# Late batches' activations rebuilt from the output buffer instead of stored and reloaded

### Which function is being tuned?

```python
x = x + tanh(g_xattn[0]) * xattn(layernorm(x), ctx, ctx, ...)
h = layernorm(x)                                  # 4096 rows x 512
scores = softmax(h @ router_w.T); topk_w, topk_idx = top_k(scores, 2)    # renormalized
g = einsum('th,ehi->tei', h, expert_gate); u = einsum('th,ehi->tei', h, expert_up)
y = einsum('tei,eih,te->th', silu(g) * u, expert_down, gates)
s = silu(h @ shared_gate) * (h @ shared_up) @ shared_down
x = x + tanh(g_ffn[0]) * (y + s)
```

### Which lines change?

`kept_x`, its stores in the first part, its loads in the late stage, the buffer `late_x2nT` and the events and waits that belong to them go. The mean and reciprocal deviation of each late batch are kept in slots of their own. The late stage normalizes each late tile from `base_out` on VectorE, turns it on TensorE into a bank that the turned products use too, copies the high part on ScalarE and subtracts for the low part on VectorE. The buffers are `xt` and `xtT` of the expert part. The two banks of `LT` are swapped.

```diff
-    kept_x = nc.dram_tensor("kept_x", (len(LATE), P, 2 * DC * S), F32).ap()
-        x2_mv = sb("x2_mv", [P, ST, 2])
+        x2_mv_all = sb("x2_mv_all", [P, 1 + len(LATE), ST, 2])
-        x2_rstd = sb("x2_rstd", [P, ST])
-        with nc.sbuf_tensor("late_x2nT", [P, 2, DC, S], F32R) as late_x2nT:
-            pass
+        x2_rstd_all = sb("x2_rstd_all", [P, 1 + len(LATE), ST])
-        LT = (bank[0], bank[1])
+        LT = (bank[1], bank[0])
...
# SyncE
-            def keep_x(b):
-                sp.wait_ge(x2lo_made.sem, x2lo_made.upto(b))
-                sp.dma_start(kept_x[LATE.index(b)], late_x[1].bitcast(F32)).then_inc(kept_x_out.sem, 16)
...
# GpSimd
-            load_late(0)
-            pool.wait_ge(gu_made.sem, gu_made.upto(TILES - 1))
-            load_late(1)
...
             for n in range(NT):
-                if n in LATE_LOADS:
-                    q = LATE_LOADS.index(n) + 2
-                    pool.wait_ge(late_gu.sem, late_gu.upto((q - 2) * ST + ST - 1))
-                    load_late(q)
                 gather(n)
# ScalarE
-                    act.wait_ge(kept_x_out.sem, kept_x_out.upto(LATE.index(b.n - 1)))
...
+            def late_x_hi(u):
+                act.wait_ge(late_x_turned.sem, late_x_turned.upto(u))
+                if u < 2:
+                    act.wait_ge(gu_made.sem, gu_made.upto(TILES - 2 + u))
+                else:
+                    act.wait_ge(late_gu.sem, late_gu.upto(u - 2))
+                k = (u + 1) % 2
+                s.copy(xtT[:, 0, k, :], LT[u % 2][:, :]).then_inc(late_xT_hi.sem, 1)
+
+            late_x_hi(0)
             expert_step(Item(0, TILES - 2), ahead2=False)
             expert_step(Item(0, TILES - 1), ahead2=False, ahead1=False)
             store_y(Item(0, TILES - 1))
+            late_x_hi(1)
...
                 late_round(u)
+                if u + 2 < LATE_TILES:
+                    late_x_hi(u + 2)
# TensorE
+            def late_turn_x(u):
+                pe.wait_ge(late_xn_made.sem, late_xn_made.upto(u))
+                if u < 2:
+                    pe.wait_ge(xt_lo_made.sem, xt_lo_made.upto(TILES - 2 + u))
+                else:
+                    pe.wait_ge(late_lo_made.sem, late_lo_made.upto(u - 2))
+                for c in range(DC):
+                    last = tr(LT[u % 2][:, c * P:(c + 1) * P], xt[:, u % 2, c * P:(c + 1) * P], ident[:, :])
+                last.then_inc(late_x_turned.sem, 1)
+
+            late_turn_x(0)
             for n in range(TILES - 2, TILES):
                 expert_step(Item(0, n), 0, 0, ahead2=False, ahead1=n + 1 < TILES)
...
-                if j == 0 and k == 0:
-                    pe.wait_ge(kept_x_in[q % 2].sem, kept_x_in[q % 2].upto(q // 2))
+                if k == 0:
+                    pe.wait_ge(late_xT_made.sem, late_xT_made.upto(u))
...
             def late_turn(u):
                 pe.wait_ge(late_act.sem, late_act.upto(u))
-                pe.wait_ge(late_lo_made.sem, late_lo_made.upto(u - 2))
+                pe.wait_ge(late_xT_made.sem, late_xT_made.upto(u))
...
+            late_turn_x(1)
             late_gate_up(0, 0)
...
                     late_gate_up(u + 1, 1)
+                if u + 2 < LATE_TILES:
+                    late_turn_x(u + 2)
                 late_down(u)
# VectorE
+            def late_norm(u):
+                if u < 2:
+                    dve.wait_ge(xt_turned.sem, xt_turned.upto(TILES - 1))
+                else:
+                    dve.wait_ge(late_x_turned.sem, late_x_turned.upto(u - 2))
+                n = LATE[u // ST] * ST + u % ST
+                v.tensor_scalar(xt[:, u % 2, :], base_out[:, n, :], x2_mv_all[:, 1 + u // ST, u % ST, 0:1],
+                                x2_rstd_all[:, 1 + u // ST, u % ST:u % ST + 1], ALU.subtract, ALU.mult
+                                ).then_inc(late_xn_made.sem, 1)
+
+            def late_xT_rest(u):
+                dve.wait_ge(late_xT_hi.sem, late_xT_hi.upto(u))
+                k = (u + 1) % 2
+                v.tensor_tensor(xtT[:, 1, k, :], LT[u % 2][:, :], xtT[:, 0, k, :], ALU.subtract
+                                ).then_inc(late_xT_made.sem, 1)
+
+            late_norm(0)
+            late_norm(1)
             expert_step(Item(0, TILES - 2), ahead2=False)
+            late_xT_rest(0)
             expert_step(Item(0, TILES - 1), ahead2=False, ahead1=False)
...
+            late_xT_rest(1)
             late_gate(0)
             late_up(0)
+            late_norm(2)
+            late_norm(3)
             for u, (some, more) in enumerate(((1, 2), (2, 2), (1, 2), (2, 2), (2, 2), (1, 2), (2, 2)), 1):
                 late_gate(u)
                 late_rest(u - 1)
+                if u + 1 < LATE_TILES:
+                    late_xT_rest(u + 1)
+                if u + 3 < LATE_TILES:
+                    late_norm(u + 3)
                 late_up(u)
                 combine(some)
                 late_sum(u - 1)
                 combine(more)
```

More of the change, by code:

```diff
@@ L51 @@
 YRING = 4
-LATE_LOADS = [9, 16]
 TRI = S + P
@@ L181, in flamingo_kernel, with x2_at @@
         x2_stat = sb("x2_stat", [P, ST, 6])
-        x2_mv = sb("x2_mv", [P, ST, 2])
+        x2_mv_all = sb("x2_mv_all", [P, 1 + len(LATE), ST, 2])
         x2_var = sb("x2_var", [P, ST])
-        x2_rstd = sb("x2_rstd", [P, ST])
-        with nc.sbuf_tensor("late_x2nT", [P, 2, DC, S], F32R) as late_x2nT:
-            pass
+        x2_rstd_all = sb("x2_rstd_all", [P, 1 + len(LATE), ST])
+        def x2_at(b):
+            return 1 + LATE.index(b) if b in LATE else 0
         x2n = sb("x2n", [P, 2, ST, D])
@@ L249, in flamingo_kernel @@
                 for k in range(YRING)]
-        late_xT = [late_x2nT, x2nT]
-        late_x = [of[:, :, :, :].rearrange("p h c s -> p (h c s)") for of in late_xT]
         def late_w(k, part, c):
@@ L371, in flamingo_kernel @@
         kept_w_in = event("kept_w_in", 16)
-        kept_x_out = event("kept_x_out", 16)
-        kept_x_in = [event(f"kept_x_in{k}", 16) for k in range(2)]
+        late_xn_made = event("late_xn_made")
+        late_x_turned = event("late_x_turned")
+        late_xT_hi = event("late_xT_hi")
+        late_xT_made = event("late_xT_made")
         y_got = [event(f"y_got{k}", 16 * TOPK) for k in range(YRING)]
@@ L455, in _ @@
                 load_next(Item(0, b), more=b + 2 < B)
[L456 to L460, removed]
             def load_tile(n, k):
@@ L589, in x2_stats @@
             def x2_stats(b):
-                rstd(b, x2_var_made, x2_var, x2_rstd, x2_rstd_made)
+                rstd(b, x2_var_made, x2_var, x2_rstd_all[:, x2_at(b.n)], x2_rstd_made)
             def load_first(e):
@@ L918, in _ @@
             s.copy(w_ring[:, 0, 0, :], stage[0]).then_inc(expert0_hi_in.sem, 1)
-            act.wait_ge(kept_x_out.sem, kept_x_out.upto(len(LATE) - 1))
             act.wait_ge(tables_made.sem, tables_made.upto(0))
@@ L1335, in late_gate_up @@
             def late_gate_up(u, k):
-                q, j = u // ST, u % ST
                 if u == 0 and k == 0:
@@ L1346, in late_gate_up @@
                     for p, (w_part, x_part) in enumerate(PARTS):
-                        last = mm(LG[u % 2][k][:, :], late_xT[q % 2][:, x_part, c, j * P:(j + 1) * P],
+                        last = mm(LG[u % 2][k][:, :], xtT[:, x_part, (u + 1) % 2, c * P:(c + 1) * P],
                                   late_w(k, w_part, c), start=(c + p == 0), stop=(c == DC - 1 and p == 2))
@@ L1537, in x2_stats @@
                     v.bn_stats(x2_stat[:, j, :], base_tile(b, j)).then_inc(post_step.sem, 1)
+                x2_mv = x2_mv_all[:, x2_at(b.n)]
                 for j in range(ST):
@@ L1549, in post_norm @@
                 for j in range(ST):
-                    v.tensor_scalar(x2n[:, b.par, j, :], base_tile(b, j), x2_mv[:, j, 0:1],
-                                    x2_rstd[:, j:j + 1], ALU.subtract, ALU.mult).then_inc(x2n_made.sem, 1)
+                    at = x2_at(b.n)
+                    v.tensor_scalar(x2n[:, b.par, j, :], base_tile(b, j), x2_mv_all[:, at, j, 0:1],
+                                    x2_rstd_all[:, at, j:j + 1], ALU.subtract, ALU.mult).then_inc(x2n_made.sem, 1)
             def keep_logits(b):
```

### What does the profiler show before the change?

How to read it: one execution, slowest core, us unless ns; L and a number is a source line. 1 busy time by engine, 2 the same in 40 slices (tenths; PEclk the granted TensorE clock), 3 DMA queues, 4 the chain that set the end, 5 groups by cost and what they waited for, 6 DMA issues and landing times.

```text
span 1121.1 us, 20851 instructions
## 1 busy us (share of the span) xinstructions
PE 1008.5 (90%) x6427; PEld 850.0 (76%) x6427; DVE 757.2 (68%) x1983; ACT 391.6 (35%) x870; POOL 421.5 (38%) x318
## 2 busy tenths in 40 slices
PE   3779999999999999989884799999999999999882
PEld 1568988898889977869773588888888888887661
DVE  2787889888898887888867444444444444445666
ACT  2644445534454344454321132223323233221100
POOL 5010221122202222022225355667566667105675
PEclk9889999999999987989786899999999999999896
DMA  7340220222112212021118735655555563926887
GB/s 256 130 192 1 77 76 11 76 76 77 39 39 77 76 65 87 20 95 39 76 42 315 267 105 183 207 168 170 198 180 170 167 210 114 337 104 216 266 296 253
DMA packets 60037, 155.62 MB, mean 139 GB/s; under 512 B 7296, under 2 KB 7296, under 8 KB 58016
## 3 DMA queue, kind: packets, MB, share of 16 engines
q0 software_dynamic: 18448, 69.22, 18.3%
q1 hardware_dynamic: 29008, 62.93, 16.3%
q10 hardware_dynamic: 12480, 22.16, 5.5%
HBM read 93.46 MB, written 60.82 MB: 138 GB/s over the span
## 4 chain that ended last, share of the span: by engine, by line
PE 74%; DVE 10%; issue 7%; DMA 4%; POOL 2%; SPq 1%; ACT 1%; POOLq 0%; DVEq 0%; ACTq 0%
PE bank L1285 19%; PE bank L1148 12%; PE bank L1303 10%; PE bank L1159 4%; PE bank L1011 4%; PE bank L1076 4%; PE bank L1347 3%; PE bank L1273 3%; PE bank L1097 2%; PE bank L1100 2%; PE bank L1098 2%; POOL w_ring L705 2%; PE bank L1123 2%; DMA routed_x<-xn 2%; PE bank L1294 2%
## 5 line engine op out<-in xcount | busy, mean ns | idle before, releaser
L1285 PE MATMUL bank<-w_ring,x2nT 128*128 x948 | 242.0, 404 | 1.8 <-DVE x2nT L1854 1.8
L1285 PEld LDWEIGHTS bank<-w_ring,x2nT 128*128 128x128 f32 x948 | 174.5, 191 | 38.0 <-issue 2.6
L1148 PE MATMUL bank<-x2nT,w_ring 128*128 128x256 f32 x1152 | 149.9, 287 | 0.0
L574 POOL DMA_INDIRECT routed_x<-x2n,slot_u x64 | 66.0, 1031 | 206.3 <-DVE slot_u L1618 191.7
L1148 PEld LDWEIGHTS bank<-x2nT,w_ring 128*128 128x128 f32 x1152 | 142.5, 193 | 0.3
L1836 DVE SCALAR_TENSOR_TENSOR ctxT<-ctxT,bank 128x256 f32<-128x256 f32 x79 | 33.3, 422 | 141.0 <-ACT ctxT L939 141.0
L1303 PE MATMUL bank<-w_ring,sh_actT 128*128 x474 | 123.7, 396 | 1.1 <-DVE sh_actT L1849 1.1
L659 POOL TENSOR_TENSOR w_ring<-area,one 128x3072 fp32r<-128x3072 f32 x14 | 74.3, 5304 | 115.5 <-PE bank L1303 115.5
L1303 PEld LDWEIGHTS bank<-w_ring,sh_actT 128*128 128x128 f32 x474 | 88.9, 188 | 22.5 <-issue 1.4
L939 ACT ACTIVATE ctxT<-bank 128x256 f32<-128x256 f32 x79 | 30.5, 386 | 192.5 <-PE bank L1285 192.5
L662 POOL TENSOR_TENSOR w_ring<-area,w_ring 128x3072 fp32r<-128x3072 f32 x14 | 95.7, 6836 | 2.5 <-POOL w_ring L659 2.5
(11 more groups left out here) (229 smaller groups left out, 2024.4 us busy)
## 6 DMA issues: line engine op xcount, KB each, us to landing
routed_y<-cs_in ACTq DMA_DIRECT2D x79, 256.0 KB, 2.2
x2n<-routed_x SPq DMA_DIRECT2D x75, 256.0 KB, 2.9
base_out<-in_x_dram SPq DMA_DIRECT2D x16, 512.0 KB, 5.0
cs_in<-in_ctx_dram SPq DMA_DIRECT2D x16, 512.0 KB, 4.0
area<-n_L_ffn_expert_gate_dram POOLq DMA_DIRECT2D x16, 512.0 KB, 4.6
area<-in_L_ffn_expert_up_dram POOLq DMA_DIRECT2D x16, 512.0 KB, 5.5
area<-n_L_ffn_expert_down_dram POOLq DMA_DIRECT2D x16, 512.0 KB, 7.5
out_dram<-base_out SPq DMA_DIRECT2D x32, 256.0 KB, 4.0
```

The lines of the kernel that those rows point to most:

```text
L574: pool.indirect_dma_start(out=routed_x, in_=x2n[:, b.par, j, :], in_offset=None, out_offset=bass.IndirectOffsetOnAxis(ap=slot_u[:, b.par, ...
L1148: last = mm(gu_bank(b.n, m)[:, at:at + S], w[:, w_part, c, m * P:(m + 1) * P], x2nT[:, x_part, c, :], start=(c + p == 0), stop=(c == DC - ...
L1285: last = mm(bank[2 + t.par][:, :], xtT[:, x_part, t.par, c * P:(c + 1) * P], w_gu[:, bass.ds(slot, 1), w_part, c, :].rearrange("p a i -> p ...
```

### What were the times without the change?

| | |
|---|---|
| time, median of 3 (lowest to highest) | 1118.34 us (1115.02 to 1119.09) |
| profiled execution: its time, its span | 1122.74 us, 1121.1 us |
| TensorE busy, mean granted clock | 1008.5 us (90%), 0.941 of full |
| VectorE, ScalarE, GpSimd busy | 757.2, 391.6, 421.5 us |
| share of engines on the chain that ended last | PE 74%, DVE 10%, issue 7%, DMA 4%, POOL 2% |
| HBM read, written | 93.46 MB, 60.82 MB |
| the gathers (L705), 64 | 66.7 us busy |

### Did it help?

Change in run time: -0.34%.

| | before | after |
|---|---|---|
| median of 20 runs each | 1118.57 us | 1115.30 us |
| lowest to highest | 1115.02 to 1123.31 | 1110.03 to 1119.25 |
| profiled execution: time, span | 1122.74, 1121.1 us | 1115.98, 1114.4 us |
| TensorE, VectorE busy | 1008.5, 757.2 us | 1001.8, 765.1 us |
| HBM read, written | 93.46, 60.82 MB | 89.26, 56.62 MB |

The ratio of after to before is 0.9966, 95% interval 0.9951 to 0.9982: 3.3 us faster, half of the 6.5 us forecast, inside the range. The spans of the two profiled executions lie 6.7 us apart. So the late stage is compared by itself, from the first gather to the end of the span: 1121.1 - 1016.2 = 104.9 us before, 1114.4 - 1014.1 = 100.3 us after.

What follows compares the result with a forecast made beforehand. The gain was bounded by the 9.5 us that the gathers can give back. The loop's 14 - 8.4 - 1, some 4.6 us, plus about 2 gave 6.5 us: likeliest 1111.8 us, range 1106.5 to 1117.5 us, 8 in 10.

Steps and rivals of the forecast that it cites:

- The gathers can give back 9.5 us at most: Late stage, GpSimd's gathers: of 13.4 us waiting for VectorE to empty a buffer, about 9.5 us is the most recoverable.
- A stall costs about 7 us, two 14: Late stage, TensorE: standing 4.9 and 5.2 us for two reloads, with slow matmuls after, costs 14 us, which the change removes.
- The added chain of 2.3 us a step, half hidden, costs 8.4 us: Late loop: turn, copy, subtraction and normalization add 2.3 us a step; about half hides, leaving 7 steps at 1.2 us.
- The entry costs 1 us: Entering the late stage: the first normalization and turn precede the last expert tiles, costing 1 us.
- Shorter gather landings and the dropped issues add about 2 us: Late stage, gathers: shorter landings and no reload issues between gathers add about 2 us to the loop's 4.6 us gain.
- The four stores in the first part cost nothing: First part: the four removed stores lie under full TensorE work, so nothing was counted for them.
- The way to slower: Late loop: all 2.3 us show in seven steps, 16 us against 14; about 1121 us; slower by over 0.5% given 0.08.

### Why was the prediction right in direction and half off in size?

Two stretches are used here. The late stage runs from the first gather to the end of the span. The loop is the part of it in which TensorE computes the eight late tiles, from the first tanh of a late tile to the last copy of a turned product.

The main cause of the small gain: the late stage has a second limit right under TensorE's, the 64 gathers of GpSimd, which need about 86 us without any wait (66.7 us of issues and 63 gaps of 0.3 us). From the issue of the last gather to the end it is another 9.3 us, so about 95 us is an estimate of the least that the stage of 104.9 us can come down to while the gathers stay. With the two reloads taken out of the kernel before and nothing else done, TensorE's 13.8 us of standing for them and of slow matmuls behind them were gone, but TensorE's loop shrank from 78.3 to 71.2 us only, the late stage by 7.0 us and the kernel by 0.6%, 6.7 us. In place of the old stalls TensorE now stood 4.7 us for VectorE, which stood for gathers to land, and lost another 1.8 us at slow pace. With half of the gathers TensorE lost only 6.5 us to the reloads, and taking them out gave all of it back: the loop shrank from 71.0 us to TensorE's own 64.5 us.

The rebuilding then costs 2.4 to 2.9 us of the late stage and 1.3 us ahead of it: 104.9 - 7.0 + 2.4 = 100.3 us of late stage, and 4.6 - 1.3 = 3.3 us. That is the measured gain, but the stages are from one profile each and good to about 2 us, and the measured gain itself is 2.0 to 5.5 us by its interval, so the agreement to the tenth is chance.

The outcome lies in the range forecast, 1106.5 to 1117.5 us, but not in the outcome called likeliest: faster by over 0.5% had been given 0.55, and within 0.5%, where the measured 0.34% lies, 0.37.

Step by step:

- "The gathers can give back 9.5 us at most": right. They gave 7.3 us of their stretch (95.6 to 88.3 us) when only the reloads went, 4.2 us (to 91.4 us) with the whole change.
- "A stall costs about 7 us, two 14": right as a size of TensorE's loss (13.8 us), wrong as a term of the sum. It was worth 7.0 us.
- "The added chain of 2.3 us a step, half hidden, costs 8.4 us": the chain of turn, copy, subtraction and normalization was sized rightly (0.44 + 0.59 + 0.69 + 0.54 = 2.26 us), its cost was not, by the same mechanism. With the rebuilding of six of the eight tiles left out the late stage was only 2.9 us shorter, and there TensorE stood 4.4 us in the loop for VectorE, as without the reloads. The new work fell largely into time that the gathers had already taken.
- The two errors cancel: 14 - 8.4 = 5.6 us of loop were forecast, 78.3 - 73.0 = 5.3 us measured. That agreement is luck: the first term was double its worth in the loop (78.3 - 71.2 = 7.1 us), the second several times its own (73.0 - 71.2 = 1.8 us).
- "The entry costs 1 us" (the first late tile is normalized and turned ahead of the last expert tiles): 1.3 us ahead of the first gather. The next tile's products start 6.11 us after those of the tile before, where they took 4.83 us. All four profiles of kernels that rebuild at the entry show 6.11 us; the kernel before without its two reloads shows 4.83 like the kernel before. The turn of the second late tile, 0.44 us, stands ahead of the first late products: the first tanh came 0.21 us before the first gather in the kernel before and 0.27 us after it in the kernel after. So the entry cost about 1.8 us in all. Here are the lines of TensorE's timeline at the entry (start us, us, engine, line, operation), of the kernel before and of the kernel after:

```profile
1000.72 3.03 PE L1285 MATMUL bank<-w_ring,x2nT 128*128 x12
...
1005.55 3.01 PE L1285 MATMUL bank<-w_ring,x2nT 128*128 x12
```

```profile
997.32 3.04 PE L1272 MATMUL bank<-w_ring,x2nT 128*128 x12
...
1002.20 0.66 PE L1325 MATMUL bank<-ident,x2n 128*128 128x128 f32 x4 [0.45 <-DVE x2n L1892]
1003.05 0.41 PE L1281 MATMUL bank<-ident,ctxT 128*128 128x128 f32 x2 [0.19 <-issue]
1003.43 3.07 PE L1272 MATMUL bank<-w_ring,x2nT 128*128 x12
```

- "Shorter gather landings and the dropped issues add about 2 us": this is the step that failed in the sum. Landings did shorten (median 5.0 to 4.5 us) and two load issues of 0.6 us went, but the gathers' own issues grew by 1.1 us, and whatever the gathers gained was already in the loop's gain, which they share. The loop's 5.3 us arrived at the end as 4.6 us, not as more: 0.5 us were lost ahead of the loop and 0.2 us behind it. Without this term the forecast was 4.6 us.
- "The four stores in the first part cost nothing": not contradicted. The kernel after with the stores and their waits put back took 1116.79 us, with an interval that spans both answers; the kernel after with one combine of VectorE moved, without stores and run beside it, 1116.45 us. The expert part started at 605.6 us in one kernel with stores and at 610.0 us in one without. A share of the stores in the gain of 1 or 2 us isn't excluded.
- The way to slower, with all 2.3 us of the added chain showing in each step, was far off, for the reason above.

### What carries over to other kernels?

Where two engines run side by side at nearly the same pace, price a stall by how far the second one lies below the first, and check with the second one's work halved, but read the stall again in that kernel: here it halved too. The same slack that eats the gain of a removed stall also hides much of the work put in its place, so estimate both against the new limit, not against the old chain. Moving one wait of a ring of buffers, without more slack in the ring's consumer, only showed it at another gather here: 3.75 + 1.49 us became 2.09 + 3.12 us.

### What did the runs show of the hardware?

An indirect gather of 128 rows of 2 KB takes GpSimd about 0.95 us, and 1.2 to 1.4 us in places, with 0.3 us between two, and lands some 4.5 to 5 us after its issue; 64 of them are an engine's worth of work, though POOL shows as 38% busy over the span (66.7 us in the 95.6 us from the first gather to the last). The Trainium skill (Perfetto Trace Analysis, section DMA Instruction — SWDGE (GPSIMD)) says that such a slice is the writing of descriptors and not the movement of data; the trace agrees, with slices of 1.04 us on average against landings of 5.0 us.

A 1 MB load in the middle of the gathers took 8.3 and 8.7 us from its start to TensorE's release; the same kind of load ahead of the gathers landed in 7.8 and 5.2 us. The Trainium skill (DMA: Bandwidth & Descriptors, section Bandwidth) gives 6.15 us for 1 MB by this path, without the writing of the descriptors. The loads here, timed with it, took from 5.2 us, less than that figure, to 8.7 us, the longest between the gathers; no run shows what of that is the shared queue.

After standing for 4.9 us TensorE's next nine or so matmuls ran at half pace (1.22 and 1.05 us for two, against 0.63 us later), at a granted clock of 0.50 of full, the lower of its two levels, 1.2 GHz. The length of the stand alone doesn't tell: with half of the gathers the twelve matmuls after 2.0 us of standing took 3.02 us against 2.77 at the full granted clock; with all gathers and no reloads a stand of 2.52 us was followed by full pace, and one of 2.17 us, 11 us later, by 1.4 us at full pace and then 3.4 us at 0.51. The lines are of the kernel before, TensorE's timeline:

```profile
1049.79 1.22 PE L1347 MATMUL bank<-w_ring,late_x2nT 128*128 128x512 f32 x2 [4.86 <-DMA late_x2nT<-kept_x]
...
1052.52 1.05 PE L1347 MATMUL bank<-w_ring,late_x2nT 128*128 128x512 f32 x2
...
1053.75 0.63 PE L1347 MATMUL bank<-w_ring,late_x2nT 128*128 128x512 f32 x2
```
